# The head of a round: second queries, keys and values between the first scores, one DMA from ScalarE, the loop turn and the degrees elsewhere

## Chip, cores and metric

The kernel runs on one core of a Trainium2 chip. The metric is the device time of one execution in microseconds (us). PE is TensorE, DVE VectorE, ACT ScalarE, POOL GpSimd and SP SyncE, whose work here is to issue DMAs.

## What is computed

A network of four layers on 32 graphs with 512 nodes of 256 features. Each layer takes `h = relu(layernorm(x))` and adds its output to x; adj is a weighted adjacency of 512 x 512 for each graph.

```python
# layer 0: sum over neighbours, two-layer perceptron
agg = epsilon * h + adj @ h
x = x + silu(rmsnorm(agg @ W1 + b1) * rms_weight) @ W2 + b2      # hidden size 1024
# layer 1: additive attention
g = h @ W.T + b
att = sigmoid((g @ a1)[:, None] + (g @ a2)[None, :] + att_b) * adj * mask
x = x + (att / (att.sum(-1) + 1e-8)) @ g * mask
# layer 2: softmax attention, 8 heads of 32
scores = q @ k.T / sqrt(32) + adj * W_e[head]        # -inf where adj == 0
x = x + (softmax(scores) @ v) @ W_o.T
# layer 3: normalized graph convolution
d = (adj.sum(-1) + 1e-5) ** -0.5
x = x + (d[:, None] * adj * d[None, :]) @ (h @ weight) + bias
```

## The kernel before

The work on a graph has a front half (layers 0 and 1) and a back half (layers 2 and 3). One round works on the back half of graph t and the front half of graph t+1 together; `phases(t, t + 1, t + 2)` writes the order of one round, separately for each engine, and each engine works strictly in the order in which its instructions are written. 29 rounds run in a hardware loop (`Fori`), the first and last ones are written out; 31 rounds have both halves. Engines wait for each other by counting semaphores.

A round has a head, 36 steps (`GRID`, g from -4 to 31), and a tail. The steps are made for the 32 scores of layer 2: 8 heads with 4 row tiles each. In step g PE makes score g+4 (a product with the mask of absent edges at line 1319 and one with queries and keys at line 1322, in two alternating PSUM banks), VectorE adds the bias and takes the row maximum (line 982, "bias i"), ScalarE takes the exponential (line 634, "exponential i"), and PE transposes the probabilities of head g // 4 (line 1331, "transposes"), which need all four exponentials of their head. Three of four transposed groups are copied to SBUF by ScalarE (line 643), the second of each head (`DVE_TURN`) by VectorE (line 991). Score i waits for bias i-2.

Between them stands the perceptron of graph t+1, in four row tiles: `tile_steps(g)` starts a new tile every 8 steps. A tile's steps are its two hidden products (banks front0 and front1), two squares on ScalarE (line 574), the norm's factor on GpSimd, `hidden` (line 859), tanh (line 581), `silu` (line 865), transposes (line 1191), a split into high and low parts (ScalarE line 533, VectorE line 742), and the down product into front2.

Matrices are kept as a high part and a low part, the rest. Queries and keys are projected for four heads at a time (g = 0 and 1 in `project_qk`). For each projection ScalarE writes the high row into the tile `qk` (line 624) and then VectorE the low row (line 968 for queries, 742 for keys). SyncE then copies 32 rows of each head to `qk_stack` in four DMAs: `part(0, 0, 2)` with both high rows, and three parts that need low rows. The score of a head waits for all four parts. The second projections use the bank `value`, after the values: the queries in step 0, the keys in step 3, which wait there for the low row of the queries, since both use one bank.

At the round's end PE works out the aggregation of graph t+2 in two halves; ScalarE and VectorE split each into T_hi and T_lo. VectorE's loop ends after the T_lo of the second half and the copy that restores the diagonal (line 849); its loop branch is at line 1124.

Of the kernel before, what the change touches and what calls it, by code (L numbers as in the profile page):

```python
# [29 lines left out]
def gnn_kernel(nc, x, adj, adjT, maskT, W1, b1, rmsw, W2, b2, WL, WLn, bL, WqT, WkT, WvT, WoT, W3, b3, cols, out):  # L30
# [5 lines left out]
    HD = D // H  # L36
# [5 lines left out]
    with ExitStack() as ctx:  # L42
# [180 lines left out]
        Q1_STEP, K1_STEP = 0, 3  # L223
# [5 lines left out]
        def down_bank(n):  # L229

            return FB[0 if n == NT - 1 else 2][:, 0:D]

# [24 lines left out]
        def _(sp):  # L257
# [15 lines left out]
            def stack(t, h):  # L273
# [17 lines left out]
                part(0, 0, 2)  # L291
# [83 lines left out]
        def _(pool):  # L375
# [72 lines left out]
            def degrees(t):  # L448

                pool.wait_ge(deg_ready, at(t, 1, 1))  # L450
# [36 lines left out]
            def phases(t, tf, nx):  # L487
                if t is not None:
                    degrees(t)
# [3 lines left out]
                if t is not None:  # L493
                    widen_inverse(t, 0)
# [36 lines left out]
        def _(act):  # L531
# [82 lines left out]
            def qk_high(t, g, i):  # L614
# [8 lines left out]
                ps = VB if g else SB_[i]  # L623
                act.activation(qk[:, 2 * i, :], ps[:, :], ACT.Identity,
                               scale=1.0 if i else q_scale[:, g:g + 1]).then_inc(qk_hi_ready, 1)

# [32 lines left out]
            def phases(t, tf, nx, prepare={}):  # L659
                b, f = t is not None, tf is not None  # L660
                if b:
                    qk_high(t, 0, 0)
                    qk_high(t, 0, 1)
                if f:
                    square(tf, 0, 0)
                if b:
                    values(t, 0)
                if f:
                    square(tf, 0, 1)
                for g in GRID:  # L670
                    if g in prepare:
                        prepare[g]()
                    if f:
                        for n, u in tile_steps(g):
                            if n and u in (1, 2):
                                square(tf, n, u - 1)
                            elif u in (4, 5):
                                tanh(tf, n, u - 4)
                            elif u in (6, 7):
                                hidden_hi(tf, n, u - 6)  # L680
                    if b and g + 4 < 4 * H:
                        exps(t, g + 4)
                    if b and g == -3:
                        values(t, 1)
# [48 lines left out]
        def _(dve):  # L733
# [216 lines left out]
            def graph(t):  # L950

                dve.wait_ge(adj_loaded, at(t, 16, 16))
                if later(t):

                    dve.wait_ge(sc_ps, at(t, 32, 0))
                    dve.wait_ge(dinv_ready, at(t, 1, 0))
                dve.tensor_scalar(unlinked[:, :, :], adj_sb[:, :, :], 0.0, None, ALU.is_equal).then_inc(unlinked_ready, 1)
                dve.tensor_reduce(deg, adj_sb[:, :, :], AX.X, ALU.add).then_inc(deg_ready, 1)
# [6 lines left out]
            def qk_low(t, g, i):  # L965
                dve.wait_ge(qk_hi_ready, at(t, 4, 2 * g + i + 1))
                if i == 0:
                    dve.scalar_tensor_tensor(out=qk[:, 1, :], in0=(VB if g else SB_[0])[:, :], scalar=q_scale[:, g:g + 1],
                                             in1=qk[:, 0, :].bitcast(F32), op0=ALU.mult,
                                             op1=ALU.subtract).then_inc(qk_lo_ready, 1)  # L970
                else:
                    lo(qk[:, 3, :], (VB if g else SB_[1])[:, :], qk[:, 2, :]).then_inc(qk_lo_ready, 1)
# [60 lines left out]
            def phases(t, tf, nx, prepare={}):  # L1033
# [5 lines left out]
                for g in GRID:  # L1039
                    if b and g + 4 < 4 * H:  # L1040
                        bias(t, g + 4)
                    if f:
                        for n, u in tile_steps(g):
                            if u == 3:
                                hidden(tf, n)
                            elif u in (4, 5):
                                silu(tf, n, u - 4)
                            elif u in (6, 7):
# [61 lines left out]
                if nx is not None:  # L1110
                    aggregated(nx, 1)
                    restore_diagonal(nx)
# [9 lines left out]
            phases(None, 0, 1, {-4: prepare_signs, 3: prepare_w2, 11: prepare_low, 19: prepare_masks, 27: prepare_shared})  # L1122
            phases(0, 1, 2)
            with dve.Fori(1, B - 2) as t:
                phases(t, t + 1, t + 2)
            phases(B - 2, B - 1, None)
# [393 lines left out]
```

## Time and profile before

| | |
|---|---|
| median of three runs | 3615.05 us (3612.17 to 3615.54) |
| the profiled execution | 3618.28 us, span 3616.5 us |
| PE busy | 3473.8 us, 96% of the span |
| VectorE busy | 2666.2 us, 74% |
| ScalarE busy | 2285.3 us, 63% |
| GpSimd busy | 958.2 us, 26% |
| chain that ended last | PE 70%, VectorE 10%, issue 9%, ScalarE 6%, DMA 2%, SyncE's queue 2% |

PE is the engine with most work, but its matmuls are pipelined, so a busy share near 100% says only that there is little room for waits. The chain shows on whom the end depends: three tenths of the span pass on other engines. The rows further down show one round of the loop, the one whose head begins at 1649.7 us.

### The profile page before, as it was taken

How to read it: one execution, taken by the hardware profiler on the slowest of the kernel's cores; microseconds unless marked ns; L12 is line 12 of the kernel's file. 1: busy time of each engine (PE TensorE's matmuls, PEld its weight loads, DVE VectorE, ACT ScalarE, POOL GpSimd, SP SyncE). 2: the span in 40 equal slices, each digit the busy share in tenths (PEclk: the TensorE clock that was granted, in tenths of full speed). 3: DMA queues.
4: the chain of work that ended last, by engine and by line, in shares of the span. 5: the costliest groups of instructions: out<-in, count | busy, mean ns of one | idle time of the engine just before them, and what ended most of it. 6: DMA issues, size and time to landing. Idle time of an engine off the chain costs nothing.

```text
span 3616.5 us, 70003 instructions
## 1 busy us (share of the span) xinstructions
PE 3473.8 (96%) x19886; PEld 2554.9 (71%) x20108; DVE 2666.2 (74%) x6666; ACT 2285.3 (63%) x5062; POOL 958.2 (26%) x2379
## 2 busy tenths in 40 slices
PE   6999999999999999999999999999999999999997
PEld 5767677767777776777677777767776677777674
DVE  6777777777777777777777777777777777777774
ACT  4666566666676666666666666666666666666664
POOL 2223331222322233322232222333222332122320
PEclk8999999999999999999999999999999999999999
DMA  3233223232232332232322323322323222233212
GB/s 101 51 90 88 75 64 86 60 93 72 71 84 58 88 91 72 64 92 53 93 76 71 81 64 82 93 70 65 92 53 93 78 71 78 69 77 93 70 54 64
DMA packets 166942, 275.09 MB, mean 76 GB/s; under 512 B 23909, under 2 KB 59877, under 8 KB 166761
## 3 DMA queue, kind: packets, MB, share of 16 engines
q1 hardware_dynamic: 166760, 273.45, 28.5%
q14 instruction: 162, 1.32, 0.1%
q8 instruction: 20, 0.33, 0.0%
HBM read 122.37 MB, written 16.78 MB: 38 GB/s over the span
## 4 chain that ended last, share of the span: by engine, by line
PE 70%; DVE 10%; issue 9%; ACT 6%; DMA 2%; SPq 2%; DVEq 0%; POOL 0%; ACTq 0%; POOLq 0%
PE turn L1331 8%; PE value L1346 6%; PE score L1372 6%; PE front L1226 6%; PE front L1164 6%; PE score L1322 6%; PE front L1134 5%; PE front L1135 5%; PE front L1136 5%; PE score L1319 3%; ACT prob L634 2%; DMA qk_stack<-qk 2%; DVE prob L982 2%; PE front L1191 2%; PE score L1362 2%
## 5 line engine op out<-in xcount | busy, mean ns | idle before, releaser
L634 ACT ACTIVATE prob<-prob,small 128x512 f32<-128x512 f32 x1024 | 736.4, 719 | 374.4 <-DVE small L982 370.6
L982 DVE CUSTOM_DVE_ANT_0 prob<-score,adj_sb,drv 128x512 f32<-128x512 f32 x1024 | 757.8, 745 | 81.8 <-PE score L1322 70.1
L1331 PE MATMUL turn<-ident,prob 128*128 128x128 f32 x4096 | 625.5, 275 | 37.5 <-DVE pT L991 24.6
L1322 PE MATMUL score<-qk_stack 128*128 128x512 f32 x1024 | 592.8, 583 | 10.5 <-DMA qk_stack<-qk 10.5
L1331 PEld LDWEIGHTS turn<-ident,prob 128*128 128x128 f32 x4096 | 481.6, 141 | 158.2 <-issue 41.8
L643 ACT ACTIVATE pT<-turn 128x512 f32<-128x512 f32 x768 | 449.5, 585 | 97.9 <-PE turn L1331 69.7
L742 DVE TENSOR_TENSOR s_lo<-front,s_hi 128x512 fp32r<-128x512 f32 x316 | 216.6, 686 | 168.5 <-ACT s_hi L533 168.5
L1319 PE MATMUL score<-unlinked,neg_mask 128*128 128x512 bf16 x802 | 306.4, 382 | 20.1 <-DVE small L982 18.4
L1134 PE MATMUL front<-w_hi,s_hi 128*128 128x256 f32 x1024 | 300.4, 293 | 0.0
L442 POOL TENSOR_TENSOR small<-small 128x1 f32<-128x1 f32 x128 | 25.9, 202 | 996.6 <-ACT aside L574 996.6
L1135 PE MATMUL front<-w_lo,s_hi 128*128 128x256 f32 x1024 | 288.7, 282 | 0.0
L1136 PE MATMUL front<-w_hi,s_lo 128*128 128x256 f32 x1024 | 288.5, 282 | 0.0
L465 POOL TENSOR_TENSOR inv_x<-small,drv 128x128 f32<-128x128 f32 x256 | 100.4, 424 | 703.2 <-DVE small L998 703.2
L1164 PE MATMUL front<-adjT_f,hid 128*128 128x512 f32 x512 | 234.8, 602 | 12.9 <-DVE adjT_f L840 10.5
L533 ACT ACTIVATE s_hi<-front 128x512 fp32r<-128x512 f32 x316 | 185.1, 586 | 94.5 <-PE front L1226 92.4
L1346 PE MATMUL value<-pT,vals 128*32 128x512 f32 x2048 | 239.9, 597 | 0.0
L1372 PE MATMUL score<-prob,hb 128*128 128x512 f32 x512 | 235.0, 602 | 4.5 <-ACT hb L545 4.5
L865 DVE SCALAR_TENSOR_TENSOR hid<-aside,hid 128x512 f32<-128x512 f32 x256 | 176.7, 690 | 75.3 <-ACT aside L581 75.2
L859 DVE SCALAR_TENSOR_TENSOR hid<-front,small,rmsw_b 128x512 f32<-128x512 f32 x252 | 177.3, 745 | 73.0 <-POOL small L446 73.0
L991 DVE COPY pT<-turn 128x512 f32<-128x512 f32 x256 | 175.5, 686 | 75.1 <-PE turn L1331 74.0
L1226 PE MATMUL front<-pT,hf 128*128 128x512 f32 x512 | 226.9, 596 | 2.0 <-DVE pT L903 2.0
L1134 PEld LDWEIGHTS front<-w_hi,s_hi 128*128 128x128 f32 x1024 | 194.3, 190 | 35.0 <-issue 26.0
(203 smaller groups left out, 7972.2 us busy)
## 6 DMA issues: line engine op xcount, KB each, us to landing
qk_stack<-qk SPq DMA_DIRECT2D x1024, 128.0 KB, 2.4
adjT_f<-in_adjT SPq DMA_DIRECT2D x32, 1024.0 KB, 5.3
adj_sb<-in_adj SPq DMA_DIRECT2D x32, 1024.0 KB, 7.4
prob<-in_adjT SPq DMA_DIRECT2D x32, 1024.0 KB, 5.4
x_new<-in_x SPq DMA_DIRECT2D x32, 512.0 KB, 4.8
out<-x_out SPq DMA_DIRECT2D x32, 512.0 KB, 3.0
pT<-in_W SPq DMA_DIRECT2D x2, 1024.0 KB, 11.2
rmsw_b<-in_rmsw SPq DMA_DIRECT2D x1, 512.0 KB
```

Source lines behind the costliest of these rows:

```text
L634: act.activation(prob[:, i % 8, :], prob[:, i % 8, :], ACT.Exp, bias=nmax[:, h, n:n + 1], scale=-1.0, accum_out=prsum[:, h, n:n + 1]).then ...
L643: act.activation(pT[:, h % HG, j, :], TB[k % 2][:, :], ACT.Copy).then_inc(pT_act, 1)
L982: dve.tensor_tensor_reduce(out=prob[:, i % 8, :], in0=SB_[i % 2][:, :], in1=adj_sb[:, n, :], scale=neg_w[:, h:h + 1], scalar=3e38, op0=ALU ...
L1134: pe.matmul(ps, a[0], b[0], start=start, stop=False)
L1135: pe.matmul(ps, a[0], b[1], start=False, stop=False)
L1136: return pe.matmul(ps, a[1], b[0], start=False, stop=stop)
L1164: last = pe.matmul(FB[d][:, :], h0[:, m, tile(d)], adjT_f[:, m, :], start=(m == 0), stop=(m == NT - 1))
L1226: last = pe.matmul(FB[d][:, :], hf[:, m, tile(d)], att[:, m, :], start=(m == 0), stop=(m == NT - 1))
L1322: pe.matmul(SB_[i % 2][:, :], qk_stack[:, h % 4, 0, tile(n)], qk_stack[:, h % 4, 1, :], start=False, stop=True).then_inc(sc_ps, 1)
L1331: last = pe.transpose(TB[k % 2][:, tile(n)], prob[:, (4 * h + n) % 8, tile(j)], ident[:, :])
L1346: last = pe.matmul(VB[HD * h:HD * h + HD, :], vals[:, j, P * g + HD * h:P * g + HD * h + HD], pT[:, h, j, :], start=(j == 0), stop=(j == N ...
L1372: last = pe.matmul(SB_[d][:, :], hb[:, m, tile(d)], adjT_b[:, m, :], start=(m == 0), stop=(m == NT - 1))
```

## The change

At the head, PE makes both hidden products before the first values. The second values stand in steps -2 and -1, each half before a score. The second keys and queries are both projected in step 0, the keys into front2 before score 4, the queries into `value` behind it, and neither waits for the other. Their high and low copies stand in step 2 (queries) and step 3 (keys). For hidden tile 0, the norm's factors, tanh, silu, its transposes and its split come one to two steps earlier. ScalarE issues the DMA of `part(0, 0, 2)` for head 0. VectorE's reduction over adj (degrees) is cut into four row tiles in steps 5, 6, 12 and 13, and GpSimd's two operations on them move behind two norms. VectorE's last two operations of a round, T_lo of the second half and the restored diagonal, move to the start of the next loop pass, so that its loop branch stands ahead of them.

```diff
-        Q1_STEP, K1_STEP = 0, 3
+        QK1_STEP = 0
+        QK1_COPY = (2, 3)
+        DEG_STEPS = (5, 6, 12, 13)
+        TANH_STEPS, SILU_STEPS, LOW_STEPS = (2, 4), (3, 4), (5, 6)
+        def qk_bank(g, i):
+            return (VB, FB[2])[i] if g else SB_[i]
...
-                part(0, 0, 2)
+                if h:
+                    part(0, 0, 2)
...
+            def stack_high(t):
+                act.wait_ge(qk_hi_ready, at(t, 4, 2))
+                if later(t):
+                    act.wait_ge(sc_ps, at(t, 32, 0))
+                act.dma_start(qk_stack[0:HD, 0, :, :].bitcast(F32),
+                              qk[0:HD, 0:3:2, :].bitcast(F32)).then_inc(stacked[0], 16)
...
                     qk_high(t, 0, 1)
+                    stack_high(t)
                 if f:
                     square(tf, 0, 0)
+                    square(tf, 0, 1)
                 if b:
                     values(t, 0)
-                if f:
-                    square(tf, 0, 1)
...
-                    if b and g == Q1_STEP + 1:
-                        qk_high(t, 1, 0)
-                    if b and g == K1_STEP + 1:
-                        qk_high(t, 1, 1)
+                    if b and g in QK1_COPY:
+                        qk_high(t, 1, QK1_COPY.index(g))
...
-                dve.tensor_reduce(deg, adj_sb[:, :, :], AX.X, ALU.add).then_inc(deg_ready, 1)
+            def degree(t, n):
+                if n == 0 and later(t):
                     dve.wait_ge(dinv_ready, at(t, 1, 0))
+                dve.tensor_reduce(deg[:, n:n + 1], adj_sb[:, n, :], AX.X, ALU.add).then_inc(deg_ready, 1)
...
+                    if b and g in DEG_STEPS:
+                        degree(t, DEG_STEPS.index(g))
...
-                    if b and g == Q1_STEP + 1:
-                        qk_low(t, 1, 0)
-                    if b and g == K1_STEP + 1:
-                        qk_low(t, 1, 1)
+                    if b and g in QK1_COPY:
+                        qk_low(t, 1, QK1_COPY.index(g))
...
+            def next_aggregate(nx):
+                aggregated(nx, 1)
+                restore_diagonal(nx)
...
+            next_aggregate(1)
             phases(0, 1, 2)
             with dve.Fori(1, B - 2) as t:
+                next_aggregate(t + 1)
                 phases(t, t + 1, t + 2)
...
+                if q == 0 and n == 0 and later(tf):
+                    pe.wait_ge(qk_lo_ready, at(tf, 4, 0))
...
                     hidden(tf, 0, 0)
+                    hidden(tf, 0, 1)
                 if b:
                     project_v(t, 0)
-                if f:
-                    hidden(tf, 0, 1)
-                if b:
-                    project_v(t, 1, (0,))
...
+                    if b and g == QK1_STEP:
+                        project_qk(t, 1, 1)
                     if b and 0 <= g < 4 * H - 4:
                         scores(t, g + 4)
+                    if b and g == QK1_STEP:
+                        project_qk(t, 1, 0)
...
-                    if b and g == -2:
-                        project_v(t, 1, (1,))
+                    if b and g in (-2, -1):
+                        project_v(t, 1, (g + 2,))
...
-                    if b and g == Q1_STEP:
-                        project_qk(t, 1, 0)
-                    if b and g == K1_STEP:
-                        project_qk(t, 1, 1)
                     if b and g >= 0:
                         turn_probs(t, g // 4, g % 4)
-                    if b and f and g in (1, 2):
-                        turn_hidden(tf, 0, g - 1)
+                    if b and f and g in (0, 1):
+                        turn_hidden(tf, 0, g)
```

Three places of the loop in the order of the instructions. First ScalarE, before: the high row of the second queries (`qk<-value,drv`) stands between exponential 5 and the high hidden row of step 2.

```order
L633 REGISTER_ALU
L634 ACTIVATE prob,small<-prob,small 128x512
L615 REGISTER_ALU
L622 ISA
L624 ACTIVATE qk<-value,drv 128x512
L589 REGISTER_ALU
L533 ACTIVATE s_hi<-front 128x512
```

ScalarE in the changed kernel, from exponential 6 on.

```order
L647 ACTIVATE prob,small<-prob,small 128x512
L655 REGISTER_ALU
L656 ACTIVATE pT<-turn 128x512
L622 REGISTER_ALU
L629 ISA
L630 ACTIVATE qk<-value,drv 128x512
L646 REGISTER_ALU
L647 ACTIVATE prob,small<-prob,small 128x512
L655 REGISTER_ALU
L656 ACTIVATE pT<-turn 128x512
L622 REGISTER_ALU
L630 ACTIVATE qk<-front 128x512
```

The queries' copy has moved behind exponential 6 and a copy of transposed probabilities, and the keys' copy, which stood behind exponential 8, now follows exponential 7 in the same way.

Second VectorE, before: the low row of the queries stands behind a copy and before bias 6, with a low hidden row and bias 7 next.

```order
L991 COPY pT<-turn 128x512
L966 REGISTER_ALU
L968 SCALAR_TENSOR_TENSOR qk<-value,drv,qk 128x512
L977 REGISTER_ALU
L982 ISA prob,small<-score,adj_sb,drv 128x512
L982 ISA small 128x1
L742 TENSOR_TENSOR s_lo<-front,s_hi 128x512
L977 REGISTER_ALU
L982 ISA prob,small<-score,adj_sb,drv 128x512
```

VectorE in the changed kernel, from the second low hidden row on; the `ISA prob,small` rows are bias 7 and bias 8.

```order
L757 TENSOR_TENSOR s_lo<-front,s_hi 128x512
L984 REGISTER_ALU
L986 SCALAR_TENSOR_TENSOR qk<-value,drv,qk 128x512
L995 REGISTER_ALU
L1000 ISA prob,small<-score,adj_sb,drv 128x512
L1000 ISA small 128x1
L984 REGISTER_ALU
L757 TENSOR_TENSOR qk<-front,qk 128x512
L995 REGISTER_ALU
L998 REGISTER_ALU
L1000 ISA prob,small<-score,adj_sb,drv 128x512
```

The low queries now stand before bias 7 and the low keys right behind it, before bias 8; before, the low keys stood behind bias 8.

Third PE, before, in step 0: from the last product of the second queries to score 5.

```order
L1136 MATMUL value<-bT_hi,wp_lo 128x512
L1327 REGISTER_ALU
L1331 MATMUL turn<-ident,prob 128x128 x4
L1319 MATMUL score<-unlinked,neg_mask 128x512
L1322 MATMUL score<-qk_stack 128x512
```

PE in the changed kernel, from the last product of the second keys (`front`) to score 5; six products of the second queries (`value`) are cut to the first and the last.

```order
L1162 MATMUL front<-bT_hi,wp_lo 128x512
L1346 REGISTER_ALU
L1347 MATMUL score<-unlinked,neg_mask 128x512
L1350 MATMUL score<-qk_stack 128x512
L1160 MATMUL value<-bT_hi,wp_hi 128x512
...
L1162 MATMUL value<-bT_hi,wp_lo 128x512
L1355 REGISTER_ALU
L1359 MATMUL turn<-ident,prob 128x128 x4
L1215 ISA
L1217 MATMUL front<-ident,hid 128x128 x4
L1347 MATMUL score<-unlinked,neg_mask 128x512
```

The second keys stand ahead of score 4, and four transposes of hidden tile 0 have come between the first probabilities' transposes and score 5.

## Rows read from the trace of the kernel before

**Rows 1.** Busy time by stretches: start:end, length, then us (instructions) per engine, clock, DMA.

```profile
core 0: us, PE busy (x) PEld busy (x) DVE busy (x) ACT busy (x) POOL busy (x), PEclk, DMA share, GB/s
...
1679.00:1717.00 38.00, 38.00 (x258) 30.97 (x263) 29.49 (x70) 28.80 (x70) 5.24 (x18) 1.00 0.18 38
1717.00:1730.00 13.00, 11.84 (x93) 8.11 (x92) 10.27 (x34) 9.19 (x18) 4.51 (x12) 1.00 0.35 122
```

**Rows 2.** The chain that ended last, 1649 to 1661: start, us, what.

```profile
1651.52 1.98 issue
...
1654.47 0.57 SPq L284
...
1655.82 2.37 DMA qk_stack<-qk
```

**Rows 3.** Timeline of PE and weight loads: start, us, instruction, [idle before <-releaser].

```profile
1657.06 0.28 PE L1134 MATMUL value<-wp_hi,bT_hi 128*128 128x256 f32 x1
...
1657.76 0.10 PEld L1319 LDWEIGHTS score<-unlinked,neg_mask 128*128 128x128 bf16 x1
...
1658.24 0.50 PE L1322 MATMUL score<-qk_stack 128*128 128x512 f32 x1 [0.32 <-DMA qk_stack<-qk]
...
1660.14 0.39 PE L1319 MATMUL score<-unlinked,neg_mask 128*128 128x512 bf16 x1 [0.25 <-DVE small L982]
...
1662.23 0.44 PE L1134 MATMUL value<-bT_hi,wp_hi 128*128 128x512 f32 x1
...
1663.67 0.60 PE L1331 MATMUL turn<-ident,prob 128*128 128x128 f32 x4
1664.11 0.38 PE L1319 MATMUL score<-unlinked,neg_mask 128*128 128x512 bf16 x1
...
1664.56 0.60 PE L1331 MATMUL turn<-ident,prob 128*128 128x128 f32 x4
...
1679.03 0.65 PE L1331 MATMUL turn<-ident,prob 128*128 128x128 f32 x4
```

**Rows 4.** Timeline of VectorE, the same columns.

```profile
1650.49 0.69 DVE L742 TENSOR_TENSOR T_lo<-front,T_hi 128x512 fp32r<-128x512 f32 x1 [3.43 <-ACT T_hi L533]
...
1654.29 0.68 DVE L742 TENSOR_TENSOR qk<-score,qk 128x512 fp32r<-128x512 f32 x1
...
1656.02 2.28 DVE L958 TENSOR_REDUCE small<-adj_sb 128x4 f32<-128x2048 f32 x1
1659.32 0.75 DVE L982 CUSTOM_DVE_ANT_0 prob<-score,adj_sb,drv 128x512 f32<-128x512 f32 x1 [1.03 <-PE score L1322]
...
1664.91 0.75 DVE L982 CUSTOM_DVE_ANT_0 prob<-score,adj_sb,drv 128x512 f32<-128x512 f32 x1
...
1667.54 0.75 DVE L968 SCALAR_TENSOR_TENSOR qk<-value,drv,qk 128x512 fp32r<-128x512 f32 x1
1668.20 0.74 DVE L982 CUSTOM_DVE_ANT_0 prob<-score,adj_sb,drv 128x512 f32<-128x512 f32 x1
...
1674.10 0.69 DVE L742 TENSOR_TENSOR qk<-value,qk 128x512 fp32r<-128x512 f32 x1 [1.94 <-ACT qk L624]
1674.71 0.74 DVE L982 CUSTOM_DVE_ANT_0 prob<-score,adj_sb,drv 128x512 f32<-128x512 f32 x1
```

**Rows 5.** Timeline of ScalarE, the same columns.

```profile
1652.61 0.60 ACT L624 ACTIVATE qk<-score 128x512 fp32r<-128x512 f32 x1 [0.60 <-PE score L1136]
1654.40 0.60 ACT L574 ACTIVATE aside<-front 128x512 f32<-128x512 f32 x1 [1.19 <-PE front L1136]
...
1666.83 0.67 ACT L624 ACTIVATE qk<-value,drv 128x512 fp32r<-128x512 f32 x1
...
1672.98 0.60 ACT L643 ACTIVATE pT<-turn 128x512 f32<-128x512 f32 x1
1673.48 0.59 ACT L624 ACTIVATE qk<-value 128x512 fp32r<-128x512 f32 x1
...
1675.50 0.72 ACT L634 ACTIVATE prob<-prob,small 128x512 f32<-128x512 f32 x1 [0.85 <-DVE small L982]
...
1678.09 0.71 ACT L634 ACTIVATE prob<-prob,small 128x512 f32<-128x512 f32 x1
```

More of the change, by code:

```diff
@@ L448, in degrees @@
             def degrees(t):
-                pool.wait_ge(deg_ready, at(t, 1, 1))
+                pool.wait_ge(deg_ready, at(t, 4, 4))
                 pool.tensor_tensor(dege, deg, wide(k_deg, NT), ALU.add).then_inc(deg_eps, 1)
@@ L487, in phases @@
             def phases(t, tf, nx):
-                if t is not None:
-                    degrees(t)
                 if tf is not None:
@@ L493, in phases @@
                 if t is not None:
+                    degrees(t)
                     widen_inverse(t, 0)
@@ L676, in phases @@
                                 square(tf, n, u - 1)
-                            elif u in (4, 5):
+                            elif n == 0 and u in TANH_STEPS:
+                                tanh(tf, n, TANH_STEPS.index(u))
+                            elif n == 0 and u in LOW_STEPS:
+                                hidden_hi(tf, n, LOW_STEPS.index(u))
+                            elif n and u in (4, 5):
                                 tanh(tf, n, u - 4)
-                            elif u in (6, 7):
+                            elif n and u in (6, 7):
                                 hidden_hi(tf, n, u - 6)
+                    if b and g == -2:
+                        values(t, 1)
                     if b and g + 4 < 4 * H:
                         exps(t, g + 4)
-                    if b and g == -3:
-                        values(t, 1)
                     if f and g == 4 * H - 4:
@@ L967, in qk_low @@
                 if i == 0:
-                    dve.scalar_tensor_tensor(out=qk[:, 1, :], in0=(VB if g else SB_[0])[:, :], scalar=q_scale[:, g:g + 1],
+                    dve.scalar_tensor_tensor(out=qk[:, 1, :], in0=qk_bank(g, 0)[:, :], scalar=q_scale[:, g:g + 1],
                                              in1=qk[:, 0, :].bitcast(F32), op0=ALU.mult,
@@ L971, in qk_low @@
                 else:
-                    lo(qk[:, 3, :], (VB if g else SB_[1])[:, :], qk[:, 2, :]).then_inc(qk_lo_ready, 1)
+                    lo(qk[:, 3, :], qk_bank(g, 1)[:, :], qk[:, 2, :]).then_inc(qk_lo_ready, 1)
             def bias(t, i):
@@ L1043, in phases @@
                         for n, u in tile_steps(g):
-                            if u == 3:
+                            if u == (3 if n else 1):
                                 hidden(tf, n)
-                            elif u in (4, 5):
+                            elif n == 0 and u in SILU_STEPS:
+                                silu(tf, n, SILU_STEPS.index(u))
+                            elif n == 0 and u in LOW_STEPS:
+                                hidden_lo(tf, n, LOW_STEPS.index(u))
+                            elif n and u in (4, 5):
                                 silu(tf, n, u - 4)
-                            elif u in (6, 7):
+                            elif n and u in (6, 7):
                                 hidden_lo(tf, n, u - 6)
@@ L1109, in phases @@
                     update3(t)
-                if nx is not None:
-                    aggregated(nx, 1)
-                    restore_diagonal(nx)
+            def next_aggregate(nx):
+                aggregated(nx, 1)
+                restore_diagonal(nx)
             stats0(0)
@@ L1282, in project_qk @@
                         pe.wait_ge(v_ready, at(t, 2, 2))
-                    else:
-                        pe.wait_ge(qk_lo_ready, at(t, 4, 3))
+                    elif later(t):
+                        pe.wait_ge(out_ready, at(t, 4, 0))
                 elif i == 0:
@@ L1292, in project_qk @@
                 for k in range(DT):
-                    last = product((VB if g else SB_[i])[:, :], (wp_hi[:, (WQ, WK)[i], k, tile(g)], wp_lo[:, (WQ, WK)[i], k, tile(g)]),
+                    last = product(qk_bank(g, i)[:, :], (wp_hi[:, (WQ, WK)[i], k, tile(g)], wp_lo[:, (WQ, WK)[i], k, tile(g)]),
                                    (bT_hi[:, k, :], bT_lo[:, k, :]), k == 0, k == DT - 1)
```

6 lines of the change are left out of this document (3 added, 3 removed).

## Prediction, made before the changed kernel had run

> **What bounds the kernel now.** I read the busy time by stretches first. From 1679 to 1717 us of the profiled execution, which is most of one round's attention steps, PE is busy 38.00 of 38.00 us, VectorE 29.49, ScalarE 28.80 and GpSimd 5.24 [rows 1]. So in that stretch PE sets the pace, and whatever makes PE enter it later is paid in full. At the round's end PE leaves 1.16 of 13.00 us idle [rows 1]. The places where a change of order can pay are the head of the round, before 1679, and that tail.
>
> Second, the chain that ended last, at the head: VectorE's loop branch shows as 1.98 us of "issue" just before the low row of the queries, SyncE issues a DMA in 0.57 us, and the last stack DMA, issued at 1655.82, lands 2.37 us later, at 1658.19 [rows 2]. Third, PE's timeline: it waits 0.32 us for that DMA at score 0 and 0.25 us for VectorE at score 2 [rows 3]. Fourth, the other end of the head: the first four transposes of head 2 start at 1679.03, 0.94 us after exponential 11 at 1678.09 [rows 3, 5]. They need exponentials 8 to 11, so PE enters its busy stretch when ScalarE lets it. The length of the head is therefore the time until exponential 11, and I lay the new order out up to there, with durations from start to start.
>
> **The change part by part.** *Loop turn.* The low keys start at 1654.29 [rows 4] only because of the turn; ScalarE's high keys start at 1652.61 and take 0.60 [rows 5]. With the turn ahead of the T_lo operation it lies in that operation's 3.43 us of waiting [rows 4]; the turn, between 1650.49 and 1653.50 [rows 2, 4], is at most 3.01, so it costs nothing there. The low keys then start at about 1653.25, 1.04 earlier. The Trainium skill (Runtime: NRT & Kernel Launch, Instruction fetch mechanics) says that a taken branch to a target outside the two instruction pages held has to fetch it first; by that rule the turn keeps its length wherever it stands, which gives the same sum.
>
> *ScalarE sends the first part.* One DMA leaves SyncE's list and stands on ScalarE between the high keys and the square. ScalarE is idle 1.19 there [rows 5], and SyncE's issue took 0.57 [rows 2], so it is covered; no DMA is issued by ScalarE in the trace. If two issuers hinder each other, at most one more issue, 0.57, comes on top. So the landing moves with the low keys, to 1657.15.
>
> *Order of the head on PE.* The first values and both hidden products come first, in another order; they end at 1657.06 as before [rows 3], and the first half of the second values (0.70, 1657.06 to 1657.76) moves behind score 1. A score pair takes 0.45 (1664.11 to 1664.56), half of it the mask, so score 0's second product starts at 1657.28 instead of 1658.24: 0.96 earlier. VectorE's bias 0 goes from 1659.32 to 1658.36 [rows 4]. Score 2 needs it and 0.82 more (1659.32 to 1660.14): 1659.18. Then score 2 0.45, half a value 0.70, score 3 0.45: 1660.78. Now come the second keys, score 4 and the second queries, 1.44, 0.45 and 1.44 (1662.23 to 1663.67): 1664.11. Two groups of four transposes at 0.44 (1663.67 to 1664.11) stand before score 5: 1664.99. Bias 5 follows 0.80 later (1664.11 to 1664.91): **1665.79, 0.88 later than before**. A VectorE operation hands on about 0.08 before its end (0.69 long at 1674.10, the next at 1674.71), so bias 5, one low hidden row and one copy take 0.67 + 0.61 + 0.61: bias 6 at 1667.68, where before it was 1668.20 [rows 4]. Up to here the change is 0.52 ahead.
>
> *The second copies, now in steps 2 and 3.* Before, in step 1 and step 4, the order is: bias, exponential, ScalarE's high row, VectorE's low row, next bias. VectorE cannot start its low row before ScalarE's, and ScalarE has its exponential (and a copy) ahead of it, which needs VectorE's bias. The rows show the price: 1.94 us idle before the low keys at 1674.10 [rows 4]. Both new copies stand so, in two steps that follow each other. Step 2: bias 6 to exponential 6 0.79 (1674.71 to 1675.50), exponential 0.71, copy 0.50 (1672.98 to 1673.48), high queries to low queries 0.71 (1666.83 to 1667.54), low queries to bias 7 0.66 (1667.54 to 1668.20): 3.37, bias 7 at 1671.05. Step 3 the same with the keys, 0.79 + 0.71 + 0.50 + 0.62 + 0.61 (1673.48, 1674.10, 1674.71): 3.23, bias 8 at 1674.28. Exponential 8 is then at 1675.07, and behind it ScalarE has work without a gap: exponentials 8, 9, 10, two squares, two copies. From exponential 9 to 11 it took 2.59 before (1675.50 to 1678.09), that is two exponentials, a square (0.67) and a copy; 0.71 + 0.50 + 0.67 come on top: 4.47. **Exponential 11 at 1679.54, the transposes of head 2 at 1680.48 instead of 1679.03: 1.45 later.** PE, which is ahead until then, waits for exponential 7 (1671.84 plus 0.94) at the transposes of head 1.
>
> *Degrees in four quarters.* One reduce took 2.28 [rows 4], so a quarter is about 0.57. Those in steps 5 and 6 stand before a copy and before bias 11: bias 11 comes at about 1678.05, and ScalarE could use it at 1678.84, 0.70 before it is free. So they cost nothing, and 0.57 each if ScalarE were free sooner. Those in steps 12 and 13 fall where VectorE is busy 29.49 of 38.00 us. GpSimd's two operations on the degrees now stand behind two norms, on an engine busy 5.24 of 38.00 [rows 1]. The reduce leaves the head, where VectorE waited for score 0 anyway. *Earlier tanh and low rows of hidden tile 0* change no step of the chain above; *PE's added wait* before the first down product, in step 7, asks for low keys made in step 3.
>
> **The sum.** The loop and its neighbours make 31 rounds that have both halves: 31 x 1.45 = 45 us. The profiled execution took 3618.28 us (span 3616.5), 3 us above the median of 3615.05; 3663 against its own time, **3660** against the median. Bounds: if PE never waits before score 5, that score starts at 1657.06 + 4 x 0.45 + 1.40 + 2.88 + 0.45 + 0.88 = 1664.47, 0.52 earlier, and the round is 0.93 longer: 3644. If the stack lands one issue later, 1.45 + 0.57 = 2.02: 3678. I take the middle, where the rows lie.
>
> **The rivals.** *Faster.* If the two handovers do not follow each other, the path from bias 6 to exponential 11 stays at the 9.89 us of before (1668.20 to 1678.09), and the lead at bias 6 remains: 0.52 x 31 = 16, 3599. For it: up to bias 6 the head is shorter, and PE has the second queries and keys done before score 5. Against: both engines work in the written order, and the same handover shows in rows 4 and 5 at its full length. It decides when the path from bias 6 is under 10.4 us instead of my 11.86.
>
> *No change.* The delay is given back where PE waits later. PE idles 1.16 us in the tail [rows 1]; if all of it is a wait for something that is not delayed, 1.45 - 1.16 = 0.29 a round remains, and 3624; with the lower bound, 0.93, nothing remains: 3615. Against: in the tail PE waits for ScalarE and VectorE, which are delayed with it.
>
> *Much slower.* ScalarE's round grows by the DMA and its waits. If its loop turn came to cost what VectorE's does, 1.98 us after the T_hi copy, the high queries would start about 1.5 us later and score 0 would lose its lead of 0.96: about 2.4 a round, 3689. Against: ScalarE's wait before the high keys ends with PE's projection [rows 5], not with its turn. The same page's rule on the two pages held would bring this about if the longer loop reached a third page; no run here shows where ScalarE's pages end.
>
> **How the numbers follow.** My forecast has 0.76, the faster rival 0.11, no change 0.09, much slower 0.04. The forecast's own range is 3640 to 3680. Stretched for cases between it and no change, 3632 to 3682 should hold 8 in 10. A difference of about 0.2%, 7 us, is what a measurement can tell here. Faster 0.11, same 0.09, slower 0.80.
>
> **What would show it.** Right: VectorE's "issue" before the low queries is gone; score 0 starts about 0.9 us earlier in the round; bias 6, 7 and 8 stand about 3.3 us apart with VectorE idle for ScalarE's qk row in both gaps; PE waits about 2 us for an exponential at the first transposes of head 1, and the transposes of head 2 come 1.4 us later, counted from the end of the aggregation. Wrong: if bias 7 follows bias 6 in 1.5 us, if the transposes of head 2 are not later, or if PE's stretch after them has gaps that were not there, the mechanism is another one. A DMA of ScalarE that lands late, or a longer turn on ScalarE, would make it wrong upward.

## The result and the profile after

The changed kernel takes 3681.14 us (median of 4 runs, 3676.64 to 3682.27) against 3615.3 us before: a ratio of 1.018, 95% interval 1.0166 to 1.0194. It is slower, as forecast, and the time lies at the upper edge of the range of 3632 to 3682; the loss is 66 us where 45 was forecast. The profiled execution took 3676.64 us (span 3674.9), 58.4 more than the profiled one before.

The round to compare with the one of rows 2 to 5 has its T_lo at 1672.62 instead of 1650.49, so its times stand against those of before after 22.13 is taken off. First PE's timeline, with the columns of rows 3, at the places that the prediction names; the last two lines are from the round after it, whose T_lo starts at 1785.09 (134.60 later than in the round of before).

```profile
1679.91 0.50 PE L1350 MATMUL score<-qk_stack 128*128 128x512 f32 x1 [0.35 <-DMA qk_stack<-qk]
...
1694.93 0.66 PE L1359 MATMUL turn<-ident,prob 128*128 128x128 f32 x4 [2.03 <-ACT prob L647]
...
1698.55 1.05 PE L1359 MATMUL turn<-ident,prob 128*128 128x128 f32 x4
...
1703.33 0.65 PE L1359 MATMUL turn<-ident,prob 128*128 128x128 f32 x4
...
1807.35 0.65 PE L1359 MATMUL turn<-ident,prob 128*128 128x128 f32 x4 [2.03 <-ACT prob L647]
...
1814.79 0.66 PE L1359 MATMUL turn<-ident,prob 128*128 128x128 f32 x4 [0.41 <-ACT prob L647]
```

The line at 1679.91 is score 0, the one at 1694.93 the first transposes of head 1, which wait 2.03 us for exponential 7, and the one at 1703.33 the first of head 2: 1681.20 on the clock of before, where rows 3 have 1679.03. The head is 2.17 us longer. In the next round the same transposes come at 1814.79, which is 1680.19: 1.16 us longer. So rounds of two kinds stand in one execution. Against the median round of the loop before, and counted from the second T_hi, the head is 2.26 us longer in the first kind and 1.32 in the second.

VectorE in the first of these rounds, with the columns of rows 4:

```profile
1675.37 0.69 DVE L757 TENSOR_TENSOR qk<-score,qk 128x512 fp32r<-128x512 f32 x1 [0.45 <-ACT qk L630]
...
1680.61 0.75 DVE L1000 CUSTOM_DVE_ANT_0 prob<-score,adj_sb,drv 128x512 f32<-128x512 f32 x1 [3.41 <-PE score L1350]
...
1687.97 0.75 DVE L1000 CUSTOM_DVE_ANT_0 prob<-score,adj_sb,drv 128x512 f32<-128x512 f32 x1 [1.13 <-PE score L1350]
...
1689.84 0.74 DVE L1000 CUSTOM_DVE_ANT_0 prob<-score,adj_sb,drv 128x512 f32<-128x512 f32 x1
...
1692.54 0.75 DVE L986 SCALAR_TENSOR_TENSOR qk<-value,drv,qk 128x512 fp32r<-128x512 f32 x1 [1.34 <-ACT qk L630]
1693.21 0.74 DVE L1000 CUSTOM_DVE_ANT_0 prob<-score,adj_sb,drv 128x512 f32<-128x512 f32 x1
...
1695.81 0.69 DVE L757 TENSOR_TENSOR qk<-front,qk 128x512 fp32r<-128x512 f32 x1 [1.85 <-ACT qk L630]
1696.41 0.74 DVE L1000 CUSTOM_DVE_ANT_0 prob<-score,adj_sb,drv 128x512 f32<-128x512 f32 x1
```

The lines from 1687.97 on are biases 5, 6, 7 and 8 with the two low rows between. Bias 7 follows bias 6 by 3.37 us and bias 8 follows bias 7 by 3.20, and in both gaps VectorE waits for ScalarE's high row. ScalarE in the same place, with the columns of rows 5:

```profile
1690.63 0.72 ACT L647 ACTIVATE prob<-prob,small 128x512 f32<-128x512 f32 x1 [0.57 <-DVE small L1000]
...
1691.83 0.68 ACT L630 ACTIVATE qk<-value,drv 128x512 fp32r<-128x512 f32 x1
1693.99 0.72 ACT L647 ACTIVATE prob<-prob,small 128x512 f32<-128x512 f32 x1 [1.49 <-DVE small L1000]
...
1695.19 0.59 ACT L630 ACTIVATE qk<-front 128x512 fp32r<-128x512 f32 x1
1697.20 0.72 ACT L647 ACTIVATE prob<-prob,small 128x512 f32<-128x512 f32 x1 [1.43 <-DVE small L1000]
```

ScalarE in its turn waits for VectorE, 1.49 and 1.43 us before exponentials 7 and 8: two engines that wait for each other in turn.

What makes the two kinds of rounds shows in the busy time by stretches, with the columns of rows 1. The first two lines are the wait at the transposes of head 1 and the 3.40 us behind it in the first round, the last two the same in the next one.

```profile
core 0: us, PE busy (x) PEld busy (x) DVE busy (x) ACT busy (x) POOL busy (x), PEclk, DMA share, GB/s
1692.70:1694.90 2.20, 0.20 (x1) 0.00 (x0) 1.26 (x3) 0.91 (x3) 0.00 (x0) 1.00 0.00 0
1696.00:1699.40 3.40, 3.40 (x12) 2.60 (x11) 2.43 (x6) 2.20 (x6) 0.00 (x0) 0.53 0.57 125
1704.00:1742.00 38.00, 38.00 (x264) 30.99 (x264) 30.39 (x72) 28.94 (x71) 6.50 (x20) 1.00 0.10 21
1804.92:1807.30 2.38, 0.40 (x2) 0.00 (x0) 1.42 (x3) 0.89 (x3) 0.00 (x0) 1.00 0.00 0
1808.40:1811.80 3.40, 3.39 (x20) 2.58 (x19) 3.40 (x8) 2.18 (x6) 0.00 (x0) 1.00 0.58 125
```

Behind the wait the granted clock is 0.53 in the first round, near the lower of its two levels (1.2 GHz), and 1.00 (2.4 GHz) in the second. In 3.40 us PE gets through 12 instructions there and 20 here, with the same DMA load (0.57 and 0.58). In 23 of the 31 rounds the transposes of head 2 start 22.7 to 22.9 us after bias 0, in the other 8 it is 21.7 to 21.8. The attention steps from 1704 to 1742 are as full as those of rows 1 (38.00 of 38.00).

### The profile page after: what moved, and what is told of

Its sections match the earlier page's. It is cut to its first block, busy times and chain, and to the rows that moved or that the text cites. A ratio compares the mean times of both kernels' runs of the same rounds, so it can differ in the third digit from the quotient of the medians.

```text
span 3674.9 us, 70237 instructions
## 1 busy us (share of the span) xinstructions
PE 3498.9 (95%) x20108; PEld 2582.5 (70%) x20108; DVE 2664.4 (73%) x6762; ACT 2293.7 (62%) x5062; POOL 962.4 (26%) x2379
## 3 DMA queue, kind: packets, MB, share of 16 engines
q14 instruction: 161, 1.32, 0.1%
## 4 chain that ended last, share of the span: by engine, by line
PE 72%; DVE 8%; ACT 8%; issue 7%; DMA 3%; SPq 2%; ACTq 0%; POOL 0%; DVEq 0%; POOLq 0%
PE turn L1359 8%; PE value L1374 6%; PE score L1400 6%; PE front L1254 6%; PE front L1190 6%; PE front L1160 5%; PE score L1350 5%; PE front L1161 5%; PE front L1162 5%; PE score L1347 4%; ACT prob L647 3%; DMA qk_stack<-qk 2%; DVE prob L1000 2%; PE front L1217 2%; PE score L1390 2%
## 5 line engine op out<-in xcount | busy, mean ns | idle before, releaser
L1359 PE MATMUL turn<-ident,prob 128*128 128x128 f32 x4096 | 636.6, 278 | 107.3 <-ACT prob L647 76.9
L1347 PE MATMUL score<-unlinked,neg_mask 128*128 128x512 bf16 x1024 | 394.9, 386 | 3.2 <-DVE unlinked L971 2.8
L1350 PEld LDWEIGHTS score<-qk_stack 128*128 128x128 f32 x1024 | 199.0, 194 | 31.7 <-DMA qk_stack<-qk 21.5
```

Source lines behind the costliest of these rows:

```text
L1347: pe.matmul(SB_[i % 2][:, :], neg_mask[:, h, :], unlinked[:, n, :], start=True, stop=False)
L1350: pe.matmul(SB_[i % 2][:, :], qk_stack[:, h % 4, 0, tile(n)], qk_stack[:, h % 4, 1, :], start=False, stop=True).then_inc(sc_ps, 1)
L1359: last = pe.transpose(TB[k % 2][:, tile(n)], prob[:, (4 * h + n) % 8, tile(j)], ident[:, :])
```

## The experiments

All are timed against the kernel before on the same chip. They ran on three chips, so kernels are compared by their ratios to the kernel before. All but the fourth start from the changed kernel.

**ScalarE's high rows ahead of the exponential.** In ScalarE's order of a step:

```diff
+                    if b and g in QK1_COPY:
+                        qk_high(t, 1, QK1_COPY.index(g))
                     if b and g + 4 < 4 * H:
                         exps(t, g + 4)
...
-                    if b and g in QK1_COPY:
-                        qk_high(t, 1, QK1_COPY.index(g))
```

> The changed kernel, but ScalarE makes the second high rows ahead of the exponential of steps 2 and 3, not behind it; nothing else moves. Theory (the handover costs: bias, exponential, copy, high row, low row, next bias): in the changed kernel's round bias 7 is 3.37 us behind bias 6 and bias 8 3.20 behind bias 7; here both gaps fall to 1.3 to 2 us, exponential 7 comes about 1.4 us earlier, PE's wait of 2.2 us before the transposes of head 1 falls to 0.8 or less, the granted clock stays at 1.00 there, and the transposes of head 2 start about 3 us earlier: 3586 us (3570 to 3605). Rival (the order of PE's head, with both second projections before score 5, sets the delay, or the DMA that ScalarE issues): both gaps shrink but the transposes of head 2 hardly move, 3660 to 3685 us.

Measured: 3588.94 us, ratio 0.9924 (0.9910 to 0.9938). VectorE's timeline of this kernel, from bias 6 to bias 8:

```profile
1650.80 0.74 DVE L1000 CUSTOM_DVE_ANT_0 prob<-score,adj_sb,drv 128x512 f32<-128x512 f32 x1
...
1652.07 0.74 DVE L986 SCALAR_TENSOR_TENSOR qk<-value,drv,qk 128x512 fp32r<-128x512 f32 x1
1652.72 0.74 DVE L1000 CUSTOM_DVE_ANT_0 prob<-score,adj_sb,drv 128x512 f32<-128x512 f32 x1
1653.40 0.69 DVE L757 TENSOR_TENSOR qk<-front,qk 128x512 fp32r<-128x512 f32 x1
1654.01 0.74 DVE L1000 CUSTOM_DVE_ANT_0 prob<-score,adj_sb,drv 128x512 f32<-128x512 f32 x1
```

None of these lines has a wait, and the gaps between the biases are 1.92 and 1.29 us. PE's wait at the transposes of head 1 falls from 2.03 to 0.59 us:

```profile
1654.45 0.65 PE L1359 MATMUL turn<-ident,prob 128*128 128x128 f32 x4 [0.59 <-ACT prob L647]
```

Two copies moved ahead on one engine turn a loss of 1.8% into a gain of 0.8%. So the loss hangs on the handover, and with it gone the change as a whole gains.

**The copies in steps 1 and 4.**

```diff
-        QK1_COPY = (2, 3)
+        QK1_COPY = (1, 4)
```

> The changed kernel with the second high and low rows in steps 1 (queries) and 4 (keys), as they stood before, and both projections still in step 0. Theory (the two handovers cost because they follow each other): bias 6 comes 1 us later than in the changed kernel, but exponential 7 about 1.1 us earlier, PE waits about 1.2 us at the transposes of head 1 in place of 2.2, the second handover then lies where ScalarE has work; the transposes of head 2 come about 0.5 us earlier in the round than in the kernel before: 3600 us (3585 to 3625). Rival (PE's order in the head is the cost, wherever the copies stand): 3660 to 3685 us.

Measured: 3622.48 us, ratio 1.0019 (1.0010 to 1.0028). Most of the loss is gone with PE's order as it was, so that order alone does not make the loss; where the copies stand does most. But the gain that I forecast is missing. VectorE's timeline shows why: the low keys, bias 9, a quarter of the degrees, a copy, bias 10, another quarter, bias 11.

```profile
1671.90 0.69 DVE L757 TENSOR_TENSOR qk<-front,qk 128x512 fp32r<-128x512 f32 x1 [2.37 <-ACT qk L630]
1672.51 0.74 DVE L1000 CUSTOM_DVE_ANT_0 prob<-score,adj_sb,drv 128x512 f32<-128x512 f32 x1
...
1673.18 0.68 DVE L976 TENSOR_REDUCE small<-adj_sb 128x1 f32<-128x512 f32 x1
1673.78 0.68 DVE L1009 COPY pT<-turn 128x512 f32<-128x512 f32 x1
1674.37 0.74 DVE L1000 CUSTOM_DVE_ANT_0 prob<-score,adj_sb,drv 128x512 f32<-128x512 f32 x1
...
1675.04 0.68 DVE L976 TENSOR_REDUCE small<-adj_sb 128x1 f32<-128x512 f32 x1
1675.64 0.74 DVE L1000 CUSTOM_DVE_ANT_0 prob<-score,adj_sb,drv 128x512 f32<-128x512 f32 x1
```

VectorE has no gap there, so each quarter moves the next bias by about 0.6 us.

**PE's wait filled.** PE makes the first hidden product of tile 1 twice (1.63 us each time), ahead of its wait; `False` leaves out the semaphore count of the added one:

```diff
                             if n and u in (0, 1):
+                                if b and n == 1 and u == 0:
+                                    hidden(tf, n, u, False)
                                 hidden(tf, n, u)
```

> The changed kernel, in which PE computes the first hidden product of row tile 1 twice (1.63 us more of work, just ahead of its 2.2 us wait for exponential 7; the second time overwrites the first). Theory (22 of 29 loop rounds of the changed kernel lose 0.7 us more than forecast since the granted clock falls to about 0.55 for some 3 us behind that wait): with the wait cut to about 0.6 us the clock stays at 1.00, every round takes about 111.7 us and the time falls to 3660 us (3655 to 3665) though work was added. Rival (PE is slow there because of the DMA load of the same stretch, or for another reason): the round stays at 112.4 us, 3680 us or more; if PE's wait is not what the chain says, 1.63 us a round on top, 3730 us.

Measured: 3663.58 us, ratio 1.0133 (1.0117 to 1.0148), by the ratios 17 us less than the changed kernel with 1.63 us more work in each round. PE's wait is now 0.40 us, and the granted clock behind it is 1.00; the lines are the transposes of head 1 on PE and the 4 us from 1692.00 on:

```profile
1690.94 0.65 PE L1360 MATMUL turn<-ident,prob 128*128 128x128 f32 x4 [0.40 <-ACT prob L647]
```

```profile
1692.00:1696.00 4.00, 3.99 (x24) 3.12 (x24) 4.00 (x10) 2.79 (x8) 0.00 (x0) 1.00 0.61 131
```

The DMA share there is 0.61, as high as in the slow stretch, so DMA load is not what slowed PE. The clock behind this wait is 1.00 in all 31 rounds, and a round takes 111.75 us (median from bias 0 to bias 0).

**The loop turn alone.** In the kernel before, only the two operations move:

```diff
-                if nx is not None:
-                    aggregated(nx, 1)
-                    restore_diagonal(nx)
...
             with dve.Fori(1, B - 2) as t:
+                next_aggregate(t + 1)
                 phases(t, t + 1, t + 2)
```

> The kernel before, with only VectorE's last two operations of a round moved to the start of the next loop pass, so that the loop turn lies in a wait. Theory: the low rows of the first keys come 1.04 us earlier; PE's 0.32 us wait for the stack DMA at score 0 goes, bias 0 comes 0.3 to 0.7 us earlier and the whole round with it: 3605 us (3593 to 3609). Rival (the turn was hidden behind PE's order anyway, or costs the same in its new place): 3613 to 3617 us.

Measured: 3598.75 us, ratio 0.9952 (0.9939 to 0.9966). This part of the change alone is a gain of 16 us.

**SyncE issues the first part again.**

```diff
-                if h:
-                    part(0, 0, 2)
+                part(0, 0, 2)
...
-                    stack_high(t)
```

> The changed kernel with all four stack DMAs of head 0 issued by SyncE again (ScalarE issues none). In the changed kernel the last of them lands 2.90 us after its issue, before 2.37, and score 0 is 0.5 us later than forecast. Theory (a second issuer delays the landing): score 0 and the whole head come 0.4 to 0.5 us earlier, 3666 us (3660 to 3672). Rival (SyncE issues all four in a row, so the last one is issued 0.3 us later and lands no sooner): 3676 to 3690 us.

Measured: 3686.04 us, ratio 1.0189 (1.0175 to 1.0202), an interval that overlaps that of the changed kernel; nothing is won, as the rival had it. In the trace bias 0 comes 0.15 us later in the round than in the changed kernel (medians over the rounds of the loop, counted from the second T_hi: 8.73 and 8.58). The last of the four DMAs does land sooner after its issue (2.36 us, in the changed kernel 2.85), but it is issued later, 5.62 us behind the second T_hi instead of 5.02. ScalarE's DMA helps, by that little.

**The copies in steps 1 and 4, the degrees in the head.**

```diff
                     graph(t)
+                    for n in range(NT):
+                        degree(t, n)
...
-                    if b and g in DEG_STEPS:
-                        degree(t, DEG_STEPS.index(g))
```

> The kernel with the second copies in steps 1 and 4, and with VectorE's four degree reductions in the head, behind the comparison with zero, in place of steps 5, 6, 12 and 13. There, bias 9 came 0.23 us earlier in the round than in the kernel before, but bias 11 0.63 us later. Theory (two quarters of the degrees, 0.6 us each, stand on the path from bias 9 to exponential 11 as soon as the handovers let ScalarE be free): bias 11 comes 1.2 us earlier, the transposes of head 2 0.65 us earlier, a round 109.83 us: 3602 us (3597 to 3607). Rival (the quarters are hidden, something else delays bias 10 and 11): 3620 to 3626 us.

Measured: 3608.22 us, ratio 0.9972 (0.9963 to 0.9982). Low keys, bias 9, copy, bias 10 and bias 11 on VectorE:

```profile
1665.95 0.69 DVE L757 TENSOR_TENSOR qk<-front,qk 128x512 fp32r<-128x512 f32 x1 [2.37 <-ACT qk L630]
1666.56 0.74 DVE L1000 CUSTOM_DVE_ANT_0 prob<-score,adj_sb,drv 128x512 f32<-128x512 f32 x1
...
1667.22 0.69 DVE L1009 COPY pT<-turn 128x512 f32<-128x512 f32 x1
1667.83 0.74 DVE L1000 CUSTOM_DVE_ANT_0 prob<-score,adj_sb,drv 128x512 f32<-128x512 f32 x1
...
1668.59 0.75 DVE L1000 CUSTOM_DVE_ANT_0 prob<-score,adj_sb,drv 128x512 f32<-128x512 f32 x1
```

From bias 9 to bias 11 it takes 2.03 us instead of 3.13. The quarters were on the path in that kernel: 1.0019 becomes 0.9972, 17 us of the 20 that were expected. But the kernel in which only the loop turn moved has 0.9952 and a median round of 109.69 us, this one 110.06: with the copies in steps 1 and 4, the rest of the change costs more than it wins.

**The degrees in the head, the copies as in the changed kernel.** The same edit on the changed kernel itself.

> The changed kernel with VectorE's four degree reductions in the head, behind the comparison with zero. Theory (in the changed kernel bias 8, not VectorE's work, sets exponentials 9 to 11, and the head's wait for score 0 hides 2.5 us): nothing is won or lost, 3676 to 3686 us. Rival (the quarters in steps 5 and 6 are on the path here too): 0.4 to 0.65 us a round, 3661 to 3669 us.

Measured: 3676.7 us, ratio 1.0163 (1.0150 to 1.0177), an interval that overlaps that of the changed kernel. Here the quarters are hidden: the transposes of head 2 move by 0.08 us (31.19 and 31.27 us behind the second T_hi, medians over the rounds of the loop), and by 0.01 in the rounds in which the clock stays at 1.00.

**High rows first, copies in steps 3 and 4.** The first experiment with `QK1_COPY = (3, 4)`.

> The kernel with the high rows ahead of the exponentials, now with the second copies in steps 3 and 4. Theory (exponential 7 still ends the wait of 0.59 us at the transposes of head 1, and the low row of the queries stands ahead of bias 7): bias 7 and exponential 7 come 0.66 us earlier, the wait goes, a round takes 108.8 us: 3571 us (3565 to 3580). Rival (exponentials 9 to 11 or the degrees then set the transposes of head 2): 3585 to 3592 us.

Measured: 3586.6 us, ratio 0.9911 (0.9898 to 0.9925): the time is the rival's, the place is not. Exponential 7, not 9 to 11, is late, because ScalarE's own high row now stands between the copy and it:

```profile
1655.09 0.58 ACT L656 ACTIVATE pT<-turn 128x512 f32<-128x512 f32 x1
1655.57 0.68 ACT L630 ACTIVATE qk<-value,drv 128x512 fp32r<-128x512 f32 x1
1656.14 0.72 ACT L647 ACTIVATE prob<-prob,small 128x512 f32<-128x512 f32 x1
```

From exponential 7 to exponential 11 it takes 6.80 us here and 6.81 in the first experiment's kernel (medians), so what exponential 7 loses is handed on whole.

**A second DMA from ScalarE.** The kernel just above, with `part(1, 0, 3)` of head 0 moved from SyncE to ScalarE, behind its first DMA:

```diff
-                part(1, 0, 3)
+                if h:
+                    part(1, 0, 3)
...
+                act.wait_ge(qk_lo_ready, at(t, 4, 2))
+                act.dma_start(qk_stack[HD:2 * HD, 0, :, :].bitcast(F32),
+                              qk[0:HD, 0:4:3, :].bitcast(F32)).then_inc(stacked[0], 16)
```

> The same kernel with the copies in steps 3 and 4, in which ScalarE issues a second of the four stack DMAs of head 0 (high queries and low keys), beside SyncE. Theory (what counts at score 0 is when the last of the four is issued): it is issued 0.65 us earlier, PE's wait of 0.54 us at score 0 goes, 0.5 us a round: 3556 us (3550 to 3563). Rival (a second issuer makes the landing later, so that nothing is won): 3567 to 3580 us.

Measured: 3586.0 us, ratio 0.9910 (0.9895 to 0.9925). Both ranges of the expectation counted on 3571 for the kernel it starts from; against the 3586.6 that this kernel took nothing is won, as the rival had it. Its chain of waits at score 0 (start, length, what):

```profile
1638.80 0.59 SPq L291
...
1639.51 3.60 DMA qk_stack<-qk
```

The last DMA is issued at 1639.51, 4.28 us behind the second T_hi at 1635.23, and lands 3.60 later. In the changed kernel it is issued at 1677.01, 5.02 behind the T_hi at 1671.99, and lands 2.85 later (7.88 and 7.87 us behind the T_hi). Issuing 0.74 us earlier moves the landing by 0.01; the DMA engines are busy 0.98 and 0.99 of the time there:

```profile
1640.50:1641.50 1.00, 1.00 (x9) 0.87 (x7) 0.00 (x0) 0.66 (x3) 0.00 (x0) 1.00 0.98 199
1641.50:1643.10 1.60, 1.30 (x11) 0.96 (x9) 0.00 (x0) 0.93 (x3) 0.93 (x3) 1.00 0.99 197
```

The Trainium skill (DMA: Bandwidth & Descriptors, Issuing engines are not separate DMA queues) says that DMAs from several engines share the same DMA engines, and that a second issuer saves no more than issue time. By that rule no more than the 0.74 us of earlier issue was to be won at score 0; the trace agrees, since the landing comes 0.01 us earlier.

**High and low rows in different steps.** ScalarE's high rows ahead of the exponentials of steps 2 and 4, VectorE's low rows in steps 3 and 4:

```diff
-        QK1_COPY = (2, 3)
+        QK1_HIGH, QK1_COPY = (2, 4), (3, 4)
...
+                    if b and g in QK1_HIGH:
+                        qk_high(t, 1, QK1_HIGH.index(g))
                     if b and g + 4 < 4 * H:
                         exps(t, g + 4)
...
-                    if b and g in QK1_COPY:
-                        qk_high(t, 1, QK1_COPY.index(g))
```

> The changed kernel with ScalarE's second high rows ahead of the exponentials of steps 2 (queries) and 4 (keys), and VectorE's low rows in steps 3 and 4, behind the biases: in step 3 neither engine has a row of the projections ahead of bias 7 and exponential 7. Theory (with the copies in steps 3 and 4, bias 7 came 0.63 us earlier than with 2 and 3, but exponential 7 only 0.14, since the high row stood ahead of it on ScalarE): exponential 7 comes 0.49 us earlier, PE's wait at the transposes of head 1 goes, a round takes 108.8 us: 3573 us (3568 to 3579). Rival (exponentials 8 to 11 set the transposes of head 2 anyway): 3583 to 3589 us.

Measured: 3566.83 us, ratio 0.9861 (0.9845 to 0.9876), the fastest of all, 1.4% under the kernel before and a little under the range that I expected. Copy and exponential 7 stand side by side on ScalarE, and the transposes of head 1 on PE have no wait (from exponential 7 to exponential 11 it is 6.81 us again):

```profile
1648.49 0.58 ACT L656 ACTIVATE pT<-turn 128x512 f32<-128x512 f32 x1
1649.04 0.72 ACT L647 ACTIVATE prob<-prob,small 128x512 f32<-128x512 f32 x1
```

```profile
1649.98 0.65 PE L1359 MATMUL turn<-ident,prob 128*128 128x128 f32 x4
```

## Why the prediction was right, and where it was not

**The second copies: right.** On the clock of before, bias 5 was forecast for 1665.79, bias 6 for 1667.68, bias 7 for 1671.05, bias 8 for 1674.28 and exponential 8 for 1675.07. Measured (minus 22.13): 1665.84, 1667.71, 1671.08, 1674.28 and 1675.07, none more than 0.05 us off. With the high rows ahead of the exponentials, the loss is gone.

The traces show one thing more. The kernel before has two round trips of the same length: bias 5 to bias 6 in rows 4 (1664.91 to 1668.20), and bias 8, the line below, to bias 9 (1674.71 in rows 4), 3.29 us each.

```profile
1671.42 0.74 DVE L982 CUSTOM_DVE_ANT_0 prob<-score,adj_sb,drv 128x512 f32<-128x512 f32 x1
```

From bias 5 to exponential 11 it is 13.19 us before and 13.46 in the changed kernel's rounds without a drop of the clock (medians). So this path costs about what it did before, handovers included. What comes later is bias 5: 15.93 us behind the second T_hi, before 14.90, and 14.32 where only the loop turn moved, because PE now has both second projections and four transposes of hidden tile 0 ahead of score 5. PE's new order pays only where it makes the handovers shorter: from bias 5 to exponential 11 it is 11.40 us with the high rows first, and 10.74 with high and low rows in different steps.

**The sum: one term was missing.** I wrote that PE "waits for exponential 7" and took its products behind that wait at full speed. In 23 of 31 rounds they ran at a granted clock of 0.50 to 0.66 (the same 3.40 us of each round). That delays the transposes at 1698.55, whose copy VectorE makes ahead of bias 10:

```profile
1699.65 0.69 DVE L1009 COPY pT<-turn 128x512 f32<-128x512 f32 x1 [1.21 <-PE turn L1359]
```

```profile
1702.39 0.72 ACT L647 ACTIVATE prob<-prob,small 128x512 f32<-128x512 f32 x1
```

The second line is exponential 11, at 1680.26 on the clock of before instead of 1679.54. The account of the profiled execution: rounds without the drop take 111.70 us from bias 0 to bias 0, rounds with it 112.40, the rounds before 110.33 (medians). 31 x 1.37 = 42.5 and 23 x 0.70 = 16.1 make 58.6; the profiled executions differ by 58.4. That it meets so closely is in part chance: from the first bias 0 to that of the last round with both halves they differ by 55.3, and by 3.1 ahead of and behind that stretch. My 45 is the first part; in it, exponential 8 to exponential 11 took 4.23 us (median of the rounds without a drop) where I had 4.47. The filled wait confirms the second: no round with a drop, and 3663.58, where 3660 was forecast without one. The other three runs of the changed kernel are 4 to 6 us longer at a mean granted clock of 0.981 or 0.982 instead of 0.984, which would fit more rounds with a drop; they have no trace. The kernel in which SyncE issues the first part has one, with a mean of 0.981 and a drop in 26 of 31 rounds. Why 8 rounds of the changed kernel escape it, with nearly the same wait (1.97 to 2.03 us), is open; they come as four pairs of neighbouring rounds.

**Score 0: two errors that met, by luck.** I let the landing of the stack follow the low keys, 1.04 us earlier. The low keys did come at 1653.24 (1653.25 forecast), but score 0 started at 1657.78 instead of 1657.28. The last DMA now took 2.85 us instead of 2.37, with the DMA engines busy 0.99 at 201 GB/s from 1677.00 to 1679.91, and issuing it still earlier did not bring the landing forward: the transfers themselves are the limit. Bias 0 was forecast 1.08 us behind score 0, as before, and came 0.70 behind it, at 1658.48 (1658.36 forecast). By the medians score 0 comes 0.36 us earlier than before and bias 0 0.73, where 0.96 was forecast for both. So little of either error reached the sum.

**The loop turn: right on the low keys, lucky behind them.** It hides in the T_lo wait: where only the turn moved, the low keys stand 2.74 us behind T_lo instead of 3.80. Alone it is worth 16 us of the execution. But score 0 comes only 0.21 us earlier there (8.03 us behind the second T_hi, before 8.24), and bias 0 0.58. The other 0.37 is a shorter way from score 0 to bias 0, which the prediction did not have (last point of this document).

**ScalarE's DMA: covered, as I said.** It costs nothing that shows and brings bias 0 forward by 0.15 us a round.

**The degrees: right, with its condition.** They cost nothing in the changed kernel and about 0.6 us a quarter where ScalarE is free sooner, as the two kernels with the copies in steps 1 and 4 show.

**The rivals.** The faster one named the point that decides: the path from bias 6 under 10.4 us. In the changed kernel, bias 6 to exponential 11 took 1702.39 - 1689.84 = 12.55 (11.59 in the rounds without a drop, where 11.86 was forecast); with the high rows first 1660.31 - 1650.80 = 9.51, and that kernel is faster. No change was wrong: from the transposes of head 2 to the next second T_hi it is 81.32 us before, 81.38 in rounds without a drop and 81.12 in those with one (medians), so at most 0.2 us is given back. A longer turn on ScalarE did not show: its high keys start 2.75 us behind the T_hi copy in both kernels.

## What to carry to other kernels

When two engines work in written order and each needs the other's last result, look at what stands between the operation that feeds the other engine and the one that waits for it: here copies placed behind an exponential made two round trips of 3.3 us, and the same copies placed ahead of it gaps of 1.92 and 1.29. To have the inputs of such copies ready sooner paid nothing while the order kept the round trips. Once such a wait is gone, work that was free (a reduction, a high row) is on the path, so lay the order out again after each step. Count a wait of PE with what follows it: here 2.0 us of waiting cost up to 0.7 us more in the products behind it.

## What I had not expected

- The granted clock fell to 0.53 behind a PE wait of 2.03 us whose like in the next round left it at 1.00.
- The last of the four stack DMAs of head 0 lands 7.9 us behind the T_hi copy whether it is issued at 5.02 or 4.28; from 1640.50 to 1643.10 the DMA engines are busy 0.98 to 0.99 at 197 to 199 GB/s.
- Moving the loop turn also shortened the time from score 0 to bias 0 from 1.08 us (1658.24 to 1659.32 in rows 3 and 4) to 0.70. The kernel in which only the turn moved shows it on PE and VectorE:

```profile
1649.93 0.50 PE L1326 MATMUL score<-qk_stack 128*128 128x512 f32 x1
```

```profile
1650.63 0.75 DVE L982 CUSTOM_DVE_ANT_0 prob<-score,adj_sb,drv 128x512 f32<-128x512 f32 x1 [1.33 <-PE score L1326]
```

The delay is VectorE's own. In the trace of before, the semaphore record with which VectorE's wait for score 0 ends stands 0.51 to 0.54 us ahead of bias 0 in every round of the loop, the first pass included, and 0.15 in the written-out rounds on either side of the loop. In the kernel in which only the turn moved, and in the changed kernel, it stands 0.14 to 0.16 ahead in all of them. Why the moved operations act there, far ahead of that bias, is open.
